# Pairwise field interaction with a small tower: another order of the lone steps, and halves added from block 11 on

**Trace summary.** One profiled execution on the slowest core, in us unless ns is written; L12 is line 12 of the kernel. 1 busy time (PEld: TensorE's weight loads), 2 busy tenths in 40 slices (PEclk: granted clock), 3 DMA queues, 4 the chain that ended last, 5 costly groups with the idle time before them and its releaser, 6 DMA issues.

```text
span 637.5 us, 11868 instructions
## 1 busy us (share of the span) xinstructions
PE 614.6 (96%) x4856; PEld 322.2 (51%) x4856; DVE 457.9 (72%) x413; ACT 70.6 (11%) x156; POOL 458.6 (72%) x386
## 2 busy tenths in 40 slices
PE   4899999999999999999999998999999999999997
PEld 2566676677567677677533333333333333333443
DVE  3477777877776787787777787889998999980000
ACT  0211100002102101101111010110100100001112
POOL 6777777777777777777777778969898999980000
PEclk9999999999999999999999999999999999999999
DMA  8334344444333443444633432313131311400000
GB/s 260 76 110 112 110 111 129 113 121 118 107 113 96 123 132 109 112 125 111 158 83 101 109 102 62 96 45 94 41 96 42 95 63 42 152 1 8 1 0 1
DMA packets 33076, 58.66 MB, mean 92 GB/s; under 512 B 9784, under 2 KB 9920, under 8 KB 32896
## 3 DMA queue, kind: packets, MB, share of 16 engines
q1 hardware_dynamic: 19584, 42.94, 21.7%
q0 software_dynamic: 9984, 10.24, 7.5%
q10 hardware_dynamic: 3456, 4.72, 2.8%
HBM read 52.89 MB, written 0.00 MB: 83 GB/s over the span
## 4 chain that ended last, share of the span: by engine, by line
PE 51%; POOL 35%; issue 11%; DVE 1%; DMA 1%; POOLq 0%; ACT 0%; DVEq 0%
POOL raw L395 31%; PE prod L455 28%; PE zsum L479 12%; PE prod L499 5%; POOL y L402 4%; PE turned L433 2%; PE prod L518 2%; DVE y L657 1%; PE turned L499 1%; PE zsum L499 1%; PE prod L462 1%; PE turned L518 1%; DMA raw<-tbl,idx 0%; DMA idx<-ids 0%; POOLq L259 0%
## 5 line engine op out<-in xcount | busy, mean ns | idle before, releaser
L657 DVE TENSOR_TENSOR y<-prod,emb 128x1024 f32<-128x1024 f32 (+1 forms) x390 | 440.7, 1190 | 101.7 <-PE prod L455 101.4
L395 POOL DMA_INDIRECT raw<-tbl,idx x312 | 295.1, 946 | 97.9 <-issue 94.5
L455 PE MATMUL prod<-emb,kw 64*128 64x256 f32 (+1 forms) x2280 | 359.1, 458 | 0.5 <-DVE y L657 0.3
L455 PEld LDWEIGHTS prod<-emb,kw 64*128 64x128 f32 x2280 | 210.2, 186 | 132.5 <-issue 75.1
L402 POOL TENSOR_TENSOR y<-y 128x1024 f32<-128x1024 f32 x70 | 163.3, 2364 | 14.4 <-DVE y L657 14.3
L479 PE MATMUL zsum<-y,cst 128*32 128x256 f32 (+1 forms) x2060 | 166.0, 435 | 5.2 <-POOL y L402 2.7
L479 PEld LDWEIGHTS zsum<-y,cst 128*32 128x32 f32 x2060 | 61.3, 109 | 96.7 <-DVE y L657 45.4
L582 ACT COPY diag<-turned 64x256 f32<-64x256 f32 (+1 forms) x59 | 25.9, 439 | 320.4 <-PE turned L433 298.6
L499 PE MATMUL prod<-z,raw 128*128 128x512 f32 x72 | 31.4, 595 | 0.0
L599 ACT COPY z<-zsum 128x256 f32<-128x256 f32 (+1 forms) x21 | 9.3, 444 | 196.0 <-PE zsum L479 189.3
L433 PEld LDWEIGHTS turned<-cst,raw 128*128 128x128 f32 x156 | 16.3, 141 | 27.8 <-issue 24.2
(11 more groups left out here) (27 smaller groups left out, 45.0 us busy)
## 6 DMA issues: line engine op xcount, KB each, us to landing
kw<-kstream SPq DMA_DIRECT2D x117, 320.0 KB
raw<-tbl,idx POOLq DMA_INDIRECT x312, 2.7
emb<-emb ACTq DMA_DIRECT2D x72, 64.0 KB, 2.4
raw<-w SPq DMA_DIRECT2D x1, 1600.0 KB, 7.0
y<-hot_tables SPq DMA_DIRECT2D x2, 512.0 KB, 7.5
hot_idx<-hot_ids SPq DMA_DIRECT2D x1, 512.0 KB, 6.1
w_sb<-w SPq DMA_DIRECT2D x1, 512.0 KB
z_rest<-z SPq DMA_DIRECT2D x32, 8.0 KB
```

What stands on the lines that cost most here:

```text
L395: pool.indirect_dma_start(raw[:, slot, i, EMBED * f:EMBED * (f + 1)], None, tables[field], bass.IndirectOffsetOnAxis(ap=idx[:, t, field:fi ...
L455: last = pe.matmul(acc[:, f, to], w[rows, :], emb_of[rows, kept(h, n), cols], start=True, stop=True, tile_position=(EMBED * f, 0))
L657: dve.tensor_tensor(y[:, v % Y_RING, :, used].rearrange("p f (k c) -> p f k c", k=two), prod[v % PRODS][:, :, used].rearrange("p f (k c) - ...
```

**Timings so far.**

| | before |
|---|---|
| median of 3 runs | 639.46 us (639.41 to 640.63) |
| the profiled execution's own time | 639.3 us |
| its span | 637.5 us |
| TensorE matmuls busy | 614.6 us (96%), x4856 |
| VectorE busy | 457.9 us (72%), x413 |
| GpSimd busy | 458.6 us (72%), x386 |
| ScalarE busy | 70.6 us (11%), x156 |
| sum matmuls (L479) | 166.0 us, x2060 |
| GpSimd adds (L402) | 163.3 us, x70, 2364 ns each |
| gathers (L395) | 295.1 us, x312, 946 ns each |
| granted TensorE clock | full in all slices |

**Computes.**

```python
e = jnp.stack([tbl_0[ids[:, 0]], ..., tbl_39[ids[:, 39]]], axis=1)      # 1024 x 40 x 64, float32
_ROW, _COL = np.triu_indices(40, k=1)                                    # 780 pairs of fields
p, q = e[:, _ROW], e[:, _COL]
z = jnp.einsum('bpk,epk,bpe->bp', p, kernel, q)                          # kernel: 64 x 780 x 64
h = jnp.concatenate([z, dense_ctx], axis=1)                              # 1024 x 796
h = jnp.maximum(h @ W_top1 + b_top1, 0.0)                                # 796 x 512
h = jnp.maximum(h @ W_top2 + b_top2, 0.0)                                # 512 x 256
y = h @ W_top3                                                           # 256 x 1
```

**Modification.** Before, `plan()` places the lone steps by rules on n, always behind the fours of block n: one alone behind blocks 1, 5 and 13, two behind 3, 7 and 15, three (two and one) behind 11 and 19. Now a table says where they stand: two behind blocks 3, 5, 7 and 15, four ahead of the fours of block 13, three (two and one) behind 19. The fours keep their order, and so does everything from block 14 on. The first step is then the four of block 2. `ADDED_FROM` is 11, so the five fours of block 10 aren't added on GpSimd.

```diff
-ADDED_FROM = 10
+ADDED_FROM = 11
...
+LONE = {3: [("behind", ("full", 1), ("full", 3))],
+        5: [("behind", ("diag", 3), ("full", 5))],
+        7: [("behind", ("full", 7), ("diag", 7))],
+        13: [("ahead", ("full", 9), ("full", 11)), ("ahead", ("diag", 11), ("full", 13))],
+        15: [("behind", ("full", 15), ("diag", 15))],
+        19: [("behind", ("full", 17), ("full", 19)), ("behind", ("diag", 19))]}
...
+    def lone(n, where):
+        for at, *some in LONE.get(n, []):
+            if at == where:
+                alone(*[(kind, b, b - 1 if kind == "full" else b) for kind, b in some])
+
     for n in range(BLOCKS):
+        lone(n, "ahead")
         for m in range(0, n - 1, 2):
             four(n, m)
-
-        if n in (11, 19):
-            alone(("full", n - 2, n - 3), ("full", n, n - 1))
-            alone(("diag", n, n))
-        elif n % 4 == 3:
-            alone(("full", n, n - 1), ("diag", n, n))
-        elif n % 2 and n not in (9, 17):
-            alone(("full", n, n - 1))
+        lone(n, "behind")
     return steps, tiles, places, mate
```

**Outcome.** Faster: a run takes 0.95% less time than it did.

| | before | after |
|---|---|---|
| median of 5 runs | 639.87 us (639.41 to 640.78) | 633.65 us (633.04 to 635.19) |
| ratio, 95% interval | | 0.9905 [0.9889, 0.9921] |
| the profiled execution's own time | 639.3 us | 635.19 us |
| its span | 637.5 us | 633.4 us |
| TensorE matmuls busy | 614.6 us, x4856 | 613.3 us, x4876 |

The kernel is 6.2 us faster. The profiled execution after is the slowest of its five. Its mean granted clock was 0.994, where two of the five had 1.000 and took 633.04 and 633.46 us; the one that gave the median, 633.65 us, had 0.996. The trace holds 20 more sum instructions (the ten unadded sums of block 10, two instructions each), and yet less time for sums.

What follows compares the result with a forecast made beforehand. The prediction took TensorE to bound the kernel and counted rounds of its sum matmuls: 1.7 + 0.9 + 0.9 us of rounds and a 2.15 us wait, 5.7 us less in all, giving 633.9 us, range 631.8 to 636.8.

Steps and rivals of the forecast that it cites:

- The rounds behind block 10's turn: Sum rounds saved: rest of first part 0.9 us, second part four rounds 1.7 us, third part net one 0.9 us.
- The wait for GpSimd's first add: Third part: TensorE's 2.15 us wait for GpSimd's first add, which stands behind all the gathers, goes.
- The first stretch: First part ahead of block 10: what the order saves is lost, since TensorE already waits there for the gather.
- The end of the third part: End of the third part: the short wait should stay, as the order from block 14 on is as before.

**Why the prediction was right, and the step that was off.**

The forecast was 633.9 us in a range of 631.8 to 636.8 us; the kernel took 633.65 us, a ratio of 0.9905 [0.9889, 0.9921]. That the two lie within 0.3 us is partly luck: behind block 10 the change gave 0.6 us more than the terms say, and ahead of it the low clock, of which the forecast had nothing, took time back in the profiled execution. The two executions with a mean clock of 1.000 took 633.04 and 633.46 us, less than the median.

**Main cause.** TensorE was busy 96% of the span, and its sums come in rounds: up to four sum matmuls, one in each column group, take about as long as one. A lone step standing alone puts two sums on one column group, and batches then have places that don't fit: a batch of nine places, 18 sums at 256 columns, took six rounds and 2.80 us before, and the batch of eight places, 16 sums, that stands there after takes four rounds and 1.93 us. The two rounds on top held one sum each and cost 0.87 us, hardly less than two full rounds of four (half of 1.93 us). Counted from the two plans, the first and the second part have 98 rounds instead of 102 each, and the third 66 instead of 67. The second half of the cause is that the saved time could pass GpSimd's queue. Its first add stands behind the last of 312 gathers, which ended between 393.5 and 395.0 us in all the profiled executions. With the new order alone, and the adds still from block 10 on, TensorE was 3.6 us earlier at the first added sum, waited 6.63 us there instead of 2.15 us, and the kernel was as slow as before (ratio 0.9999 [0.9987, 1.0012]). With the adds from block 11 on alone it was 0.3% faster (0.9972). Together they give 0.95%. So neither half is worth much by itself: the order makes the time, and the later first add lets it through. The chain of work that ended last agrees: 35% of the span ran over GpSimd before and 4% after.

**The rounds behind block 10's turn** (forecast: two rounds, 0.9 us, in the rest of the first part; four rounds, 1.7 us, in the second part; one round net, 0.9 us, in the third): right. From the turn of block 10 to the last wait of the third part the kernel took 520.01 us before and 513.71 us after, 6.30 us less, where the terms of that stretch sum to 5.7 us. Seven rounds fewer account for 3.5 us (six of 0.43 us and one of 0.86 us). TensorE's waits for other engines fell from 4.87 to 2.38 us, 2.5 us less: the 2.15 us for the first add, 0.4 us for ScalarE's copy of z and three short waits for VectorE of 0.3 us each are gone, less two of 0.46 us for VectorE that came with the lone steps in a row. About 0.3 us has no account. Split in two and measured against the adds from block 11 on in the old order, the new order up to block 7 alone gave 3.05 us in this stretch (2.8 us expected), the new order from block 9 on alone 2.43 us (2.7 us expected, less small waits).

The way in which four sums share a round agrees with the Trainium skill, "TensorEngine Tiling (Array Packing)", section "Performance Considerations", by which a stationary side of at most 32 columns allows four tiles side by side: here four sums at 512 columns take 1.07 us, and six or eight take 1.92 us.

**The wait for GpSimd's first add** (forecast: 2.15 us, gone): right in the trace after, whose first added sum has no wait. As a term of its own it was put too simply: it isn't 2.15 us plus the rounds by two separate ways, since all that TensorE gains ahead of it would have been added to the wait. The forecast had this right for the change as a whole only because the first add was moved by more than TensorE gained. After the change GpSimd, its gathers done, waited 7.96 us for the first halves, where the forecast had over 10 us.

**The first stretch** (forecast: what is saved ahead of block 10 is lost in the wait for its gather, neither gain nor cost): this is the step that was off, in place and in size. With the new order up to block 7 only and the adds from block 11 on, TensorE waited for gathers of earlier blocks (0.75 and 1.79 us) and not for block 10's, since a lone step of blocks 0 and 1 that had stood first now comes after the fours of blocks 2 and 3. These waits, 2.5 us against 1.5 us in the old order, took the saved 0.87 us, as forecast in sum. But the clock fell behind them, to 0.57 between 38 and 42 us: 32 sum instructions took 3.57 us instead of 1.93 us, and block 10 was turned 1.74 us later than in the old order. In the profiled execution of the changed kernel the clock fell earlier, to 0.51 between 22 and 26 us, and block 10 was turned 2.19 us late: 0.8 us of it is a later landing of the hot tables, 0.7 us slower first instructions behind that landing, and 0.7 us is what was left of the 2.9 us that the low clock cost, as most of them fell on time that the vanished waits for gathers and the saved rounds had set free. What comes out is 633.0 and 633.5 us where the mean clock was 1.000, 633.65 us at 0.996, and 634.4 and 635.2 us at 0.994.

**The end of the third part** (forecast: the short wait stays): right, 0.59 us before and after, as the order from block 14 on is the same and GpSimd adds without a break there.

What stays open: whether the new first steps make the fall of the clock more frequent. Of the six profiled executions the three with the old first steps kept the full clock from 16 us up to their last matmul. Of the three with the new ones, two had the low clock in the first products (sixteen instructions in 3.79 us) and one had it from 38 us on. For the other executions only the mean clock is known, and it doesn't say where the clock was low: with the adds from block 11 on alone the profiled execution had a mean of 0.998 and lost all of that behind its last matmul, where it costs nothing. No run changed the first steps alone, so this is a hint and no proof.

**What to carry to other kernels.**

Where small matmuls share the array in groups, count rounds per batch, not matmuls: an item that takes an odd share of the groups leaves a batch behind it that doesn't divide, and moving it cost little here (0.3 us more waiting for VectorE where four such items stood in a row). Before adding up such savings, look for a point that another engine's queue holds at a fixed time, such as work standing behind all gathers; what is saved ahead of it is worth nothing until that point is moved too. Here one change alone measured as nothing and the other as 0.3%, and together they gave 0.95%.

**What the runs showed of the hardware.**

A wait of 6.63 us on TensorE cost 1.56 us on top of itself: the 12 sum instructions behind it took 3.47 us instead of 1.91 us, at a granted clock of 0.50 (1.2 GHz), while a wait of 2.15 us left the clock at 1.00. The same happened where I hadn't expected it, behind a wait of only 1.79 us: with the new order up to block 7 only, TensorE had waited 0.75 us up to 26.43 us and 1.79 us up to 36.82 us, and 32 sum instructions took 3.57 us instead of 1.93 us, at a mean clock of 0.57 from 38 to 42 us. Early in the program the clock can fall in one execution and not in another behind the same waits: behind waits of 1.64 and 0.72 us for ScalarE it was 0.51 from 22 to 26 us in the changed kernel's profiled execution, and 1.00 in the one with the new order up to block 7 only. Over the 21 executions of the kernel before on the second chip the time goes with the mean clock, 639.4 to 640.4 us at 0.999 or more and 640.8 to 643.0 us below; where in the program these lost clock isn't on record.
